# Transformer block with retention attention and routed experts on one core: four PSUM banks in turn, four score banks at once, unrolled batch loop

**Profile.** How to read it: one execution, slowest core, us unless ns; L and a number is a source line. 1 busy time by engine, 2 the same in 40 slices (tenths; PEclk the granted TensorE clock), 3 DMA queues, 4 the chain that set the end, 5 groups by cost and what they waited for, 6 DMA issues and landing times. The chain is left out here.

```text
span 601.7 us, 12184 instructions
## 1 busy us (share of the span) xinstructions
PE 520.8 (87%) x3300; PEld 320.0 (53%) x3300; DVE 343.8 (57%) x1158; ACT 307.1 (51%) x794; POOL 349.4 (58%) x326
## 2 busy tenths in 40 slices
PE   4688888798999999899989999899998998874970
PEld 3235544465566555655655557456575566552640
DVE  2644556755865587447856586549764964271212
ACT  2210360168456754576456745485468545644760
POOL 2313743872387667675776748576776676443525
PEclk9676886899999999899999999899999999887995
DMA  8800000300031122302040023111131113024131
GB/s 252 235 19 0 1 18 2 96 7 18 24 103 45 35 59 59 90 22 69 27 113 17 26 66 93 45 35 57 55 91 35 41 45 103 23 58 126 51 84 53
DMA packets 47653, 36.09 MB, mean 60 GB/s; under 512 B 3312, under 2 KB 44400, under 8 KB 47344
## 3 DMA queue, kind: packets, MB, share of 16 engines
q1 hardware_dynamic: 43504, 27.06, 16.2%
q0 software_dynamic: 4096, 8.43, 4.8%
HBM read 20.30 MB, written 15.18 MB: 59 GB/s over the span
## 5 line engine op out<-in xcount | busy, mean ns | idle before, releaser
L1431 POOL TENSOR_TENSOR head_rstd<-head_var,minus_half 128x16 f32<-128x16 f32 x32 | 93.3, 2917 | 111.6 <-DVE head_var L1052 109.1
L530 PE MATMUL bank<-w_sb,xT 128*128 x240 | 128.2, 617 | 0.0
L1211 DVE TENSOR_TENSOR act_sb<-silu_h,bank 128x256 f32<-128x256 f32 x120 | 50.2, 418 | 107.1 <-ACT silu_h L809 101.7
L802 ACT ACTIVATE xT<-bank,mod_ffn 128x128 f32<-128x128 f32 x120 | 54.9, 458 | 101.6 <-PE bank L519 101.5
L1037 DVE TENSOR_TENSOR probs<-bank,tab 128x512 f32<-128x512 f32 x128 | 82.4, 686 | 37.7 <-PE bank L414 27.4
L414 PE MATMUL bank<-q_heads,kT 32*128 32x512 f32 x256 | 83.9, 691 | 2.9 <-DVE probs L1037 2.7
L1467 POOL DMA_INDIRECT y_back<-results,dest_back x64 | 61.7, 964 | 40.7 <-issue 29.1
L1447 POOL DMA_INDIRECT rows<-n_rows,dest x64 | 63.5, 993 | 29.3 <-issue 17.1
L555 PE MATMUL bank<-w_sb,actT 128*128 x480 | 76.8, 283 | 1.3 <-ACT y_rows L822 1.3
L809 ACT ACTIVATE silu_h<-bank 128x256 f32<-128x256 f32 x120 | 46.1, 384 | 46.2 <-PE bank L530 46.2
L547 PEld LDWEIGHTS bank<-tab,act_sb 128*128 128x128 f32 x240 | 31.7, 143 | 66.2 <-ACT xT L802 28.2
(11 more groups left out here) (155 smaller groups left out, 856.1 us busy)
## 6 DMA issues: line engine op xcount, KB each, us to landing
tile_rows<-rows SPq DMA_DIRECT2D x24, 322.5 KB, 3.9
results<-y_rows SPq DMA_DIRECT2D x24, 320.0 KB, 3.6
x_sb<-in_x SPq DMA_DIRECT2D x8, 256.0 KB, 2.8
w_sb<-in_w SPq DMA_DIRECT2D x1, 2048.0 KB, 18.1
out<-out_sb SPq DMA_DIRECT2D x7, 256.0 KB, 2.9
w_sb<-in_w SPq DMA_DIRECT2D x1, 1024.0 KB, 14.3
rows<-n_rows,dest POOLq DMA_INDIRECT x64, 2.3
y_back<-results,dest_back POOLq DMA_INDIRECT x64, 2.5
```

What stands on the lines that cost most here:

```text
L530: pe.matmul(h_bank[k % 2][:], xT[:, k % 2, :], w13_sb[:, bass.ds(tile_experts[k % 4], 1), :].rearrange("p o c -> p (o c)"), start=True, st ...
L802: act.activation(xT[:, k % 2, :], tileT_bank[:, 0:P], ACT.Identity, bias=mod_ffn[:, 0:1], scale=mod_ffn[:, 1:2]).then_inc(xT_ready, 1)
L1211: dve.tensor_tensor(act_sb[:, k % 2, :], silu_h[:, k % 2, :], h_bank[k % 2][:, I:2 * I], ALU.mult).then_inc(act_ready, 1)
L1431: pool.tensor_tensor(head_rstd[:], head_var[:, t % 2], minus_half[:], ALU.pow).then_inc(pool_norm_step, 1)
```

**Starting point.**

| | before |
|---|---|
| time, median of 3 runs | 607.88 us (605.6 to 608.43) |
| profiled execution: its own time, its span | 603.47 us, 601.7 us |
| TensorE matmul busy | 520.8 us (87%), 3300 instructions |
| VectorE busy | 343.8 us (57%) |
| ScalarE busy | 307.1 us (51%) |
| GpSimd busy | 349.4 us (58%) |
| mean granted TensorE clock | 0.922 |

**Reference program.**

```python
mod = (silu(c) @ wmod).reshape(8, 6, 1, 128)          # shifts, scales, gates
h = layernorm(x) * (1 + ca) + sa
q, k, v, g = h @ q_w + q_b, (h @ k_w + k_b) * KEY_DIM ** -0.5, h @ v_w + v_b, h @ g_w + g_b
qr, kr = theta_shift(q), theta_shift(k)
qk = einsum('bhmd,bhnd->bhmn', qr, kr) * mask         # causal, decays with m - n
out = einsum('bhmn,bhnd->bhmd', qk / clip(|sum qk|, 1), v)
out = (out - mean) / sqrt(var + 1e-5)                 # per head
x = x + ga * ((silu(g) * out) @ o_w + o_b)
h = layernorm(x) * (1 + cb) + sb
mult, sel = sparse_mixer_top2(h @ gate_w.T)           # two of eight experts
x = x + gb * sum_e mult_e * (silu(h @ w1_e.T) * (h @ w3_e.T)) @ w2_e.T
```

**Patch.** Four banks are taken in turn instead of three. The output of a tile, the transposed normed rows, the logits and the ranks, which shared a bank of their own, take their places in the same turn. The four score groups of a tile are issued together, and those of tile t + 1 ahead of the value product of tile t; the masked scores alternate between two buffers. The order on VectorE and ScalarE follows: the second part of the choice of experts, `pick(b, 1)`, stands ahead of expert step 8. The batch loop is written out on every engine, and all semaphore waits are for constants. `FILLS` lists every fill of the whole program in order, and `take` waits for the fill four places before. The matrix products themselves are the same.

```diff
-TURNS = 3
-
-
-USES = """
-        raw3 hT gatedT2 q qrot k krot oproj2 gatedT3 oproj3 kT mod vg0 vg1 vg2 vg3 score00
-        score01 score02 score03 score10 score11 score12 raw0 score13 state0 score20 score21
-        score22 state1 score23 raw1 score30 score31 score32 score33 gatedT0 state2 raw2
-        oproj0 gatedT1 oproj1
+TURNS = 4
+
+
+PASS = """
+        raw3 hT gatedT2 q qrot k krot oproj2 gatedT3 oproj3 kT mod vg0 vg1 vg2 normed2T vg3 logits
+        score00 score01 score02 score03 score10 score11 score12 score13 out0 raw0 ranks state0
+        score20 score21 score22 score23 out1 state1 raw1 score30 score31 score32 score33 out2
+        gatedT0 state2 raw2 oproj0 gatedT1 out3 oproj1
         """.split()
-LATE = [f"raw{T - 1}"] + [f"{name}{t}" for t in (T - 2, T - 1) for name in ("gatedT", "oproj")]
-USE = {name: k for k, name in enumerate(USES)}
-assert len(USES) % TURNS == 0
+LATE = [f"raw{T - 1}", "normed2T", "logits", "ranks"] + [f"{name}{t}" for t in (T - 2, T - 1) for name in ("gatedT", "oproj")]
+FILLS = [(i - (name in LATE), name) for i in range(B + 1) for name in PASS if 0 <= i - (name in LATE) < B]
+FILL = {use: k for k, use in enumerate(FILLS)}
...
-        probs = sb("probs", [P, NH, P])
+        probs = sb("probs", [P, 2, NH, P])
...
-        out_bank = banks[4]
         turn = banks[8 - TURNS:]
...
-            return turn_of(i, name) * len(USES) + USE[name] + 1
-
-        def bank(name):
-            return turn[USE[name] % TURNS]
+            return FILL[i, name] + 1
+
+        def bank(i, name):
+            return turn[FILL[i, name] % TURNS]
...
             def take(i, name):
 
-                at = turn_of(i, name)
-                k = USE[name] - TURNS
-                if k < 0:
-                    at -= 1
-                last = USES[k % len(USES)]
-                if not isinstance(at, int) or at >= 0:
-                    pe.wait_ge(reader(last), read_at(at - 1 if last in LATE else at, last))
-                return bank(name)
+                k = FILL[i, name] - TURNS
+                if k >= 0:
+                    pe.wait_ge(reader(FILLS[k][1]), read_at(*FILLS[k]))
+                return bank(i, name)
...
-            def scores(i, t, groups):
+                filled(last)
+
+            def scores(i, t):
 
                 pe.wait_ge(qk_ready, (i + 1) * 2)
                 pe.wait_ge(heads_ready, i + 1)
-                for g in groups:
+                for g in range(NG):
                     ps = take(i, f"score{t}{g}")
                     rows = slice(g * HP, (g + 1) * HP)
                     filled(pe.matmul(ps[:].rearrange("p (h m) -> p h m", h=HG), kT[rows, t * P:(t + 1) * P],
-                                     q_heads[rows, :, t * P:(t + 1) * P], start=True, stop=True), i, f"score{t}{g}")
-
-            def values(i, t, b):
+                                     q_heads[rows, :, t * P:(t + 1) * P], start=True, stop=True))
+
+            def values(i, t):
...
-                if b is not None and t == 0:
-                    pe.wait_ge(logits_read, b + 1)
-                if b is not None and t == 1:
-                    pe.wait_ge(ranks_read, b + 1)
                 if t == 0:
                     pe.wait_ge(reader(f"vg{T - 1}"), read_at(i, f"vg{T - 1}"))
-
-                if t or not_first(i):
-                    pe.wait_ge(outT_ready, i * T + t)
+                out_bank = take(i, f"out{t}")
                 if t:
                     for g in range(NG):
                         pe.matmul(out_bank[:, g * P:(g + 1) * P], state[:, g * HG:(g + 1) * HG, :],
@@ -439,23 +399,23 @@
                     ps = out_bank[:, g * P:(g + 1) * P]
                     for j in range(HG):
                         h = g * HG + j
-                        last = pe.matmul(ps[j * HP:(j + 1) * HP, :], v_sb[:, t, h, :], probs[:, h, :],
+                        last = pe.matmul(ps[j * HP:(j + 1) * HP, :], v_sb[:, t, h, :], probs[:, t % 2, h, :],
                                          start=(t == 0), stop=True, skip_group_check=True)
-                last.then_inc(out_full, 1)
+                filled(last)
...
                 if b is not None:
                     logits(b)
-                scores(i, 0, range(TURNS))
+                scores(i, 0)
                 if f is not None:
                     tile_step(f, 7)
-                scores(i, 0, range(TURNS, NG))
-                if f is not None:
                     tile_step(f, 8)
-                values(i, 0, b)
-                scores(i, 1, range(TURNS))
+                scores(i, 1)
+                values(i, 0)
                 if f is not None:
                     tile_step(f, 9)
                 transpose_out(i, 0)
                 if b is not None:
-                    rank(b, i)
-                scores(i, 1, range(TURNS, NG))
+                    rank(b)
                 state_update(i, 0)
                 if f is not None:
                     tile_step(f, 10)
-                scores(i, 2, range(TURNS))
-                values(i, 1, b)
+                scores(i, 2)
+                values(i, 1)
                 if f is not None:
                     tile_step(f, 11)
                 state_update(i, 1)
                 if f is not None:
                     tile_step(f, 12)
-                scores(i, 2, range(TURNS, NG))
                 transpose_out(i, 1)
                 if f is not None:
                     tile_step(f, 13)
-                values(i, 2, b)
-                scores(i, 3, range(TURNS))
+                scores(i, 3)
+                values(i, 2)
                 if f is not None:
                     tile_step(f, 14)
-                scores(i, 3, range(TURNS, NG))
                 transpose_gated(i, 0)
                 state_update(i, 2)
                 if f is not None:
@@ -641,10 +596,10 @@
                 transpose_out(i, 2)
                 out_project(i, 0)
                 transpose_gated(i, 1)
+                values(i, 3)
                 if f is not None:
                     tile_step(f, 16)
                 out_project(i, 1)
-                values(i, 3, b)
...
-            with pe.Fori(3, B - 1) as i:
+            for i in range(3, B - 1):
...
-            def mask_scores(i, t, groups):
+            def mask_scores(i, t):
                 if t == 0 and not not_first(i):
                     dve.wait_ge(masks_loaded, 16)
-                if t or not_first(i):
-                    dve.wait_ge(out_full, i * T + t)
-                for g in groups:
+                if t >= 2:
+                    dve.wait_ge(turn_full, filled_at(i, f"out{t - 2}"))
+                elif not_first(i):
+                    dve.wait_ge(turn_full, filled_at(i - 1, f"out{T - 2 + t}"))
+                for g in range(NG):
                     dve.wait_ge(turn_full, filled_at(i, f"score{t}{g}"))
-                    dve.tensor_tensor(probs[:, g * HG:(g + 1) * HG, :],
-                                      bank(f"score{t}{g}")[:].rearrange("p (h m) -> p h m", h=HG),
+                    dve.tensor_tensor(probs[:, t % 2, g * HG:(g + 1) * HG, :],
+                                      bank(i, f"score{t}{g}")[:].rearrange("p (h m) -> p h m", h=HG),
                                       causal.unsqueeze(1).to_broadcast([P, HG, P]), ALU.mult)\
-                       .then_inc(read, count(i, f"score{t}{g}", "dve"))
+                       .then_inc(read, 1)
 
             def head_variance(i, t):
...
-                mask_scores(i, 0, range(TURNS))
+                mask_scores(i, 0)
                 if f is not None:
                     tile_step(f, 7)
-                mask_scores(i, 0, range(TURNS, NG))
+                if b is not None:
+                    pick(b, 1)
                 if f is not None:
                     tile_step(f, 8)
-                if b is not None:
-                    pick(b, 1)
-                mask_scores(i, 1, range(TURNS))
+                mask_scores(i, 1)
                 if f is not None:
                     tile_step(f, 9)
                 if b is not None:
                     take_ranks(b)
                 head_variance(i, 0)
-                mask_scores(i, 1, range(TURNS, NG))
                 add_state(i, 0)
                 if b is not None:
                     route(b, f)
                 if f is not None:
                     tile_step(f, 10)
-                mask_scores(i, 2, range(TURNS))
+                mask_scores(i, 2)
                 if f is not None:
                     tile_step(f, 11)
+                add_state(i, 1)
+                if f is not None:
                     tile_step(f, 12)
-                add_state(i, 1)
-                mask_scores(i, 2, range(TURNS, NG))
                 if not is_last(i):
                     norm1_stats(i + 1)
                 head_variance(i, 1)
                 if f is not None:
                     tile_step(f, 13)
-                mask_scores(i, 3, range(TURNS))
+                mask_scores(i, 3)
                 if f is not None:
```

(78 more changed lines are left out.)

108 lines of the change are left out of this document (50 added, 58 removed).

**After the run.** Run time went up by 5.2%.

The changed kernel takes 637.74 us, the kernel before in the same comparison 606.74 us: a ratio of 1.0517 (95% interval 1.0473 to 1.0561), 31 us slower. The profiled execution took 637.6 us with a span of 635.8 us. From the page after: the span, the busy times, TensorE's slices and the granted clock.

What follows compares the result with a forecast made beforehand. TensorE was taken to bound the steady part, its products following nearly without a gap. Savings of 47 us less 43 us of added stalls gave about -4 us, so 603 us, range 592 to 616.

Steps and rivals of the forecast that it cites:

- Four score groups side by side: TensorE's scores: four groups of 32 rows together take 1.1 us, saving 1.05 us a tile, 34 us in all.
- The written-out loop: Batch loop: writing it out removes 6.8 us of waits at its three turns back.
- The wait for the k copy: Value projections: with four banks they wait for the k copy one product later, taking back about 7 of 8.7 us.
- The value products wait for the masking of the next scores: TensorE's value products: stalls of about 3.3, 2.5 and 0.8 us, 6.6 us an element, 43 us in all.
- The way to slower that the prediction named: VectorE falls further behind as ranks and state arrive late; 2 us more in six elements gives 615 us; slower: chance 0.32.

**Why the prediction was wrong.**

The prediction was 603 us, range 592 to 616 us, a gain of about 4 us; the kernel took 637.7 us against 606.7 us before. Its sum was 47 us of savings (34, 7 and 6.8 us, which make 47.8) against 43 us of new waits. In the profiled spans TensorE's busy time fell by 8 us, where the sum had 34 us, and its idle time rose by 42 us, where the sum had 29 us (43 less 7 and 6.8). Of the savings only that of the loop was far off. What was missing is the lower clock behind the idle stretches (0.50 for 6.8 and 3.4 us in element 6), a meeting of VectorE and GpSimd that the new order brought about, and two new waits on ScalarE.

**Four score groups side by side, 34 us: nearly right.** The score instructions' busy time fell from 83.9 to 52.9 us, by 31 us. Eight instructions of 512 columns take 1.14 us, where six and then two had taken 1.13 and 1.12 us. VectorE's part did not get shorter with it: the four groups were ready in 1.14 us, and VectorE needed 2.48 us to mask them, 0.62 us each, where it had needed 1.89 us for three, 0.63 us each.

**The written-out loop, 6.8 us: too small.** With only the loops written out the kernel before took 593.2 us, 12.5 us less. The sum had counted TensorE's wait at the three turns of the loop alone. Elements 3 to 5, which end in a turn, took 64.7 to 65.4 us before and 61.5 to 61.6 us then, 3.5 us less each; one wait of 2.3 us is in that, and the rest is a further idle 0.6 us and matmuls at the granted clock of 0.50, which the kernel before had for 3.4 us from 249 us and again from 378 us (means of the three elements 0.984 to 0.989) and the written-out one did not have in elements 2 to 6 (1.00).

**The wait for the k copy, 7 us: right, but given back.** It fell from 8.7 to 2.6 us. Two new waits on ScalarE, of 0.8 and 0.9 us in six elements, cost 10.2 us together; the sum had no term for them, and no run took them out. The second is that of the logits, which before had a bank outside the turn.

**The value products wait for the masking of the next scores, 6.6 us an element: mechanism right, places shifted.** Measured in element 6 were 0.9, 2.2 and 0.9 us. The first was forecast as 3.3 us and is short only because TensorE had just waited 3.2 us for expert step 7, which VectorE does behind all four maskings; the prediction did not see that the next expert step needs this result. In all 7.2 us in that element. Over the span TensorE waited 31.6 us for masked scores at the state and value products and 20.5 us for expert step 7, where before these were 1.9 and 0.5 us; the sum had 43 us. The way to slower that the prediction named, VectorE falling further behind, was the right place, but it came from the choice of experts and not from late ranks and states, and it was priced at 2 us an element. With the value products put back ahead of the next scores, and all else as changed, the kernel took 612.0 us, 25.7 us less.

**The step that failed first: waits were priced as idle time alone.** In element 6 the granted clock fell from 1.00 to 0.50 for 6.8 us behind a wait of 3.2 us and for 3.4 us about one of 2.2 us, and the state and value products behind the second took 2.04 + 1.77 us in place of 1.13 + 1.08 us. Over the span TensorE was busy for 512.8 us. The kernel before with its loops written out had 518.1 us, and the score groups save 31 us of it, so about 26 us of matmul time came back. The lower clock explains 22 us of it at most, by this estimate: the mean granted clock of the two profiled spans, 0.900 of 635.8 us and 0.930 of 590.2 us, stands for about 128 and 83 us at 0.50 if all the rest is at 1.00 (of 635 windows of 1 us in the changed kernel 493 show 1.00 and 109 show 0.50), and 45 us more at half the clock cost no more than 22 us if nothing is slowed more than twofold (the state and value products above took 1.6 to 1.8 times as long). The rest was not traced. With products that nothing reads put in the two waits, the kernel did more work and took 622.7 us, 15 us less; the mean clock of elements 3 to 6 rose from 0.93 to 0.975.

A wait of 2.2 us did not come with a lower clock each time. In the changed kernel the same second wait came with a clock of 0.50 for 3.4 us in elements 2, 3, 5 and 6 and not in element 4, and with GpSimd's operations cut to a quarter in elements 2, 4 and 6 and not in 3 and 5. And in the kernel with the added products 3.4 us at 0.50 remained in each of elements 2 to 6, behind three waits of 0.4 to 0.9 us close together, which stand in the changed kernel too, with the clock at 1.00 behind them. What decides between these cases is open.

**The step that failed second: VectorE's durations were taken over from before.** The choice of experts ahead of the first masking took 4.9 to 5.3 us in elements 3 to 7, where it had taken at most 2.8 us and takes 1.6 us in element 2, where GpSimd has nothing to sum. Three of its operations with both inputs in SBUF (L1073, L1080, L1088) ran for 1.03 to 1.25 us while GpSimd's three additions and products of 1.26 to 1.30 us went on, in place of 0.18 to 0.19 us; the maskings behind them, which read PSUM, kept their 0.62 us beside GpSimd's next two operations of 0.45 and 1.26 us. Why the two engines hold each other up was not shown; that the slowing comes with GpSimd's operations, the run that cuts them shows. Before, GpSimd began 1.1 to 1.4 us after the logits were read, so that it mostly met maskings; after, less than 0.2 us. In the traces GpSimd's start has hardly moved (in element 6, 23.8 us from the element's start in the kernel before with its loops written out, 23.9 us after), but the reading of the logits has, from 22.7 to 23.9 us. The two new waits on ScalarE, 1.7 us, less the 1.1 us that the k copy gave back, are half of that 1.2 us; no wait in the trace names the other half. With GpSimd's three operations cut to a quarter the choice took 2.4 to 3.0 us, and the kernel 608.5 us, 29.2 us less. That shift of the logits is read from the traces and was not tried by a run of its own.

**The main cause.** Against the kernel before with only its loops written out, the rest of the change costs 44.5 us, and two edits together give back 43.4 us of it (594.3 us): the value products ahead of the next scores, and GpSimd's operations cut to a quarter. So the loss is the new waits of TensorE for VectorE, which come from the scores being issued ahead of the values and from the slowed choice of experts, and the lower clock behind them. In the profiled spans of the two kernels (590.2 and 635.8 us) TensorE's idle time grew by 50.9 us, and its busy time fell by 5.3 us: 31.2 us saved on the scores less some 26 us, 22 us of them at most from the clock. Alone the edits gave 25.7 and 29.2 us, so neither cause can be given a share of its own: they overlap by 11.5 us. Moving expert step 7 ahead of the maskings alone gave 4 us, hardly more than the spread of the runs, because the wait came back at the first value product.

Two things limit this. With both edits the kernel is back at the time of before with written-out loops (594.3 against 593.2 us), although its score groups still take 21 us less: 16.7 us more of idle time, 10.2 us of it the two waits on ScalarE, stand against that. And the cut of GpSimd's operations takes work out, and what it would give in the kernel before was not tried, so some of the 29.2 and of the 43.4 us may be that. With both edits the stretch from element 7 to the end took 156.9 us against 160.1 us, which would fit, while elements 2 to 6 took 8.5 us more in all.

**What to carry to other kernels.**

Where TensorE is nearly full and another engine empties its banks, packing more products side by side may only move the wait, as it mostly did here (31 us of busy time saved at the scores, 42 us more idle time in all): ask what the next instruction of TensorE needs from the engine that has just been handed four banks at once. Price an idle stretch on TensorE by the clock behind it too, as here the 0.50 for 6.8 us behind a wait of 3.2 us, and find that price in the rows at that clock (1.94 us where 1.08 us is usual). When a change shifts one engine by a microsecond, look at which instructions of VectorE and GpSimd then run at the same time, since their durations before hold only for the old meeting: here 0.18 us became 1.03 to 1.25 us.

**What was not expected of the hardware.**

- Behind the wait of 3.2 us in element 6 the granted clock was 0.50 for 6.8 us. Around one of 2.2 us it was at 0.50 for 3.4 us in four elements of five, and at 1.00 in the fifth. With useless products in the place of the idle time it was 1.00 there, but 3.4 us an element at 0.50 remained behind three waits of 0.4 to 0.9 us close together.
- An operation of VectorE on 32 elements a partition, both inputs in SBUF, took up to 1.25 us instead of 0.18 us beside a GpSimd operation of 1.30 us, while in the kernel before three maskings of 512 elements out of PSUM beside two operations of 1.27 us took their 0.63 us each.
- Writing out a loop of four passes, on all engines, was worth 12.5 us (2%), and the longer program cost nothing that the trace shows: the elements of the former loop take 61.4 to 61.6 us, as does element 2, which had been written out all along.
